# A gated two-layer block on eight cores: both smoothed FFN rows on VectorE, one scale step each, and the up-scale row halved later

### What does this kernel compute?

```python
x = x + tanh(g_xattn[0]) * xattn0(layernorm(x), ctx)
x = x + tanh(g_ffn[0]) * lora_ffn(layernorm(x), A, B, Wr, br)
x = x + tanh(g_xattn[1]) * xattn1(layernorm(x), ctx, Wq, bq, Wk, bk)
x = x + tanh(g_ffn[1]) * ffn1(layernorm(x), ...)

def _dynamic_quant(x, inv_smooth):
    xs = x.astype(float32) * inv_smooth
    scale = maximum(max(abs(xs), axis=-1, keepdims=True) / 127.0, 1e-8)
    q = clip(round(xs / scale), -127.0, 127.0)
    return (q, scale)

# ffn1, x is 128 rows x 1024 per batch
x_flat = x.reshape(-1, 1024).astype(bfloat16)
qg, sg = _dynamic_quant(x_flat, inv_gate)
qu, su = _dynamic_quant(x_flat, inv_up)
gate_out = (qg @ w_gate.T) * sg * s_wgate
up_out = (qu @ w_up.T) * su * s_wup
inter = clip(silu(gate_out) * up_out, -10.0, 10.0).astype(bfloat16)
qi, si = _dynamic_quant(inter, inv_inter)
out = (qi @ w_down.T) * si * s_wdown
```

### Which lines change?

GpSimd no longer multiplies the normalised row with the gate's smoothing vector; VectorE does it, at the head of a new step `codes_g` that also finds the gate's scale. A second new step, `codes_u`, multiplies for up and finds the up scale, so each scale is found by itself over 1024 elements instead of both in one search over 2048. ScalarE's two roundings wait for one scale each. In batches 0 and 1, TensorE transposes the gate's codes ahead of up's, and ScalarE copies them in that order. On VectorE the steps of batch 0 now both stand between `weights.22` and `weights.23`, and `halve.0` moves from behind `weights.17` to behind `weights.23`.

```diff
 tensor:
-project.167-175 turn3.2 project.176-191 turn_u.0 turn_g.0 scores1.2 gate.0 turn_probs1.2 turn3.3 pv1.2 scores1.3 up.0
-turn_u.1 turn_probs1.3 turn_g.1 pv1.3 gate.1 turn_inter.0 down.0 up.1 turn_g.2 turn_u.2 gate.2 up.2 turn_g.3 turn_u.3
+project.167-175 turn3.2 project.176-191 turn_g.0 turn_u.0 scores1.2 gate.0 turn_probs1.2 turn3.3 pv1.2 scores1.3 up.0
+turn_g.1 turn_probs1.3 turn_u.1 pv1.3 gate.1 turn_inter.0 down.0 up.1 turn_g.2 turn_u.2 gate.2 up.2 turn_g.3 turn_u.3
 vector:
-weights.17 halve.0 scores1.0 norm3.2 weights.18 turn_probs1.0 lora.3 pv1.0 weights.19 scores1.1 weights.20 norm3.3
-codes.0 turn_probs1.1 weights.21 pv1.1 weights.22 scales.0 weights.23 codes.1 scales.1 scores1.2 turn_probs1.2 gate.0
-pv1.2 scores1.3 halve.1 silu.0 turn_probs1.3 scale_i.0 pv1.3 codes.2 gate.1 scales.2 down.0 codes.3 scales.3 gate.2
+weights.17 scores1.0 norm3.2 weights.18 turn_probs1.0 lora.3 pv1.0 weights.19 scores1.1 weights.20 norm3.3
+turn_probs1.1 weights.21 pv1.1 weights.22 codes_g.0 codes_u.0 weights.23 halve.0 codes_g.1 codes_u.1 scores1.2 turn_probs1.2 gate.0
+pv1.2 scores1.3 halve.1 silu.0 turn_probs1.3 scale_i.0 pv1.3 codes_g.2 gate.1 codes_u.2 down.0 codes_g.3 codes_u.3 gate.2
 silu.1-2 scale_i.1 gate.3 scale_i.2 silu.3 down.1 scale_i.3 down.2-3
 scalar:
-turn_u.0 turn_g.0 scale_g.1 scores1.2 turn_probs1.2 turn3.3 gate.0 scale_u.1 mean4.2 scores1.3 turn_probs1.3 norm4.2
-turn_u.1 turn_g.1 scale_i.0 mean4.3 turn_inter.0 norm4.3 scale_g.2 scale_u.2 turn_g.2 turn_u.2 gate.1 scale_g.3 gate.2
+turn_g.0 turn_u.0 scale_g.1 scores1.2 turn_probs1.2 turn3.3 gate.0 scale_u.1 mean4.2 scores1.3 turn_probs1.3 norm4.2
+turn_g.1 turn_u.1 scale_i.0 mean4.3 turn_inter.0 norm4.3 scale_g.2 scale_u.2 turn_g.2 turn_u.2 gate.1 scale_g.3 gate.2
 scale_u.3 turn_g.3 turn_u.3 scale_i.1 gate.3 turn_inter.1 scale_i.2 turn_inter.2 scale_i.3 turn_inter.3
 gpsimd:
-load_ffn.1 var3.3 var4.0 codes.0 var4.1 codes.1 gate.0 var4.2 silu.0 codes.2 var4.3 gate.1 codes.3 down.0 gate.2
+load_ffn.1 var3.3 var4.0 var4.1 gate.0 var4.2 silu.0 var4.3 gate.1 down.0 gate.2
 silu.1-2 gate.3 silu.3 down.1-2

@@ gpsimd
-            def codes(b):
-
-                pool.wait_ge(xb_ready.sem, xb_ready.at(b))
-                if b == 0:
-                    pool.wait_ge(row_loaded[0], 16)
-                nc.gpsimd.tensor_tensor(codes_g[b], xb[b], ig_bc, ALU.mult).then_inc(xs_g_done.sem, 1)
@@ scalar, round_g and round_u
-                act.wait_ge(rs_gu.sem, rs_gu.at(b))
+                act.wait_ge(rs_g.sem, rs_g.at(b))
...
-                act.wait_ge(rs_gu.sem, rs_gu.at(b))
+                act.wait_ge(rs_u.sem, rs_u.at(b))
@@ vector
-            def codes(b):
+            def codes_gate(b):
                 v.wait_ge(xb_ready.sem, xb_ready.at(b))
+                if b == 0:
+                    v.wait_ge(row_loaded[0], 16)
+                nc.vector.tensor_tensor(codes_g[b], xb[b], ig_bc, ALU.mult).then_inc(xs_g_done.sem, 1)
+                v.wait_ge(xs_g_done.sem, xs_g_done.at(b))
+                code_scale(codes_g[b], sm[:, b, 11:12], scale_g[b], rscale_g[b], rs_g)
+
+            def codes_up(b):
                 if b == 0:
                     v.wait_ge(row_loaded[1], 16)
                 nc.vector.tensor_tensor(codes_u[b], xb[b], iu_bc, ALU.mult).then_inc(xs_u_done.sem, 1)
-
-            def find_scales(b):
-
                 v.wait_ge(xs_u_done.sem, xs_u_done.at(b))
-                v.wait_ge(xs_g_done.sem, xs_g_done.at(b))
-                code_scale(codes_gu[b], sm[:, b, 11:13], sm[:, b, 14:16], sm[:, b, 17:19], rs_gu)
+                code_scale(codes_u[b], sm[:, b, 12:13], scale_u[b], rscale_u[b], rs_u)
```

More of the change, by code:

```diff
@@ L225, in flamingo_gated_two_layers @@
         qiT = [t.rearrange("p (k t) -> p k t", k=KI) for t in qiT_flat]
-        codes_gu = [t[:, 0:2 * D].rearrange("p (n d) -> p n d", n=2) for t in ffn]
         codes_bits_g, codes_bits_u, inter_bits = ([t.bitcast(BF16)[:, 0::2] for t in ts] for ts in (codes_g, codes_u, xs_i))
@@ L283, in flamingo_gated_two_layers @@
             "low_done", "router_logits", "router_exp", "low_scaled", "low_lo", "lora_out"))
-        xs_g_done, rs_gu, rs_i, xs_u_done, xs_i_done = (event(n) for n in ("xs_g_done", "rs_gu", "rs_i", "xs_u_done", "xs_i_done"))
+        xs_g_done, rs_g, rs_u, rs_i, xs_u_done, xs_i_done = (event(n) for n in ("xs_g_done", "rs_g", "rs_u", "rs_i", "xs_u_done", "xs_i_done"))
         rounded_g, rounded_u, rounded_i = event("rounded_g"), event("rounded_u"), event("rounded_i")
@@ L453, in _ @@
             run("gpsimd", {"var1": lambda b: rsqrt(0, b), "var2": lambda b: rsqrt(1, b), "var3": lambda b: rsqrt(2, b), "var4": lambda b: rsqrt(3, b),
-                 "ctx": split_ctx, "load_ffn": load_ffn, "codes": codes, "gate": scale_gate, "silu": smooth_inter, "down": add_out})
+                 "ctx": split_ctx, "load_ffn": load_ffn, "gate": scale_gate, "silu": smooth_inter, "down": add_out})
         @block.scalar
@@ L1044, in _ @@
                  "turn_probs1": lower_probs(1, "probs1", lambda b: att_bank[b][:, 1, 0:P], inv1, sum1, coef1), "pv1": x3,
-                 "halve": halve, "codes": codes, "scales": find_scales,
+                 "halve": halve, "codes_g": codes_gate, "codes_u": codes_up,
                  "gate": scale_gate, "silu": silu, "scale_i": find_scale_i, "down": scale_down})
```

### What does the profiler show before the change?

The page is one execution under the profiler, slowest core; times in us unless marked ns, Lnnn a source line. Parts: engine busy times, 40 slices in busy tenths (PEclk is TensorE's granted clock), DMA queues, the critical chain, the costliest instruction groups (busy, mean ns, idle before and its releaser), DMA issues.

```text
span 196.4 us, 3057 instructions; the slowest of 8 cores (190.6 to 196.4 us)
## 1 busy us (share of the span) xinstructions
PE 179.1 (91%) x1172; PEld 150.7 (77%) x1172; DVE 130.9 (67%) x224; ACT 110.9 (56%) x194; POOL 55.4 (28%) x65
## 2 busy tenths in 40 slices
PE   7889999999999999999999985999999997887870
PEld 7568889788889888999999974999899774343330
DVE  1268776749682967735746606439999378999864
ACT  5275735462484458535575505277399779777530
POOL 2000150430030431310025000114042046878490
PEclk9999999999999999999999998799999999999999
DMA  6989789785210300447755999999700000020025
GB/s 128 258 330 330 205 279 288 264 256 168 72 58 3 107 0 0 157 167 254 214 134 121 154 204 201 259 206 170 229 2 5 0 0 0 2 81 29 0 107 213
DMA packets 12590, 27.76 MB, mean 141 GB/s; under 512 B 1696, under 2 KB 4768, under 8 KB 12576
## 3 DMA queue, kind: packets, MB, share of 16 engines
q1 hardware_dynamic: 9968, 24.43, 39.1%
q0 software_dynamic: 2608, 3.15, 11.8%
HBM read 28.62 MB, written 2.10 MB: 156 GB/s over the span
## 4 chain that ended last, share of the span: by engine, by line
PE 53%; SPq 13%; DMA 12%; DVE 12%; ACT 5%; issue 2%; POOL 1%; DVEq 0%; ACTq 0%
PE kg L656 9%; PE kg L650 9%; PE kg L653 9%; DMA ctxT_raw<-in_s_wup_dram 7%; SPq L339 5%; DMA ctx_raw<-in_ctx_dram 5%; PE double L798 4%; PE single L715 3%; DVE sm L990 3%; SPq L336 2%; DVE kT_room L998 2%; PE double L756 2%; PE single L682 2%; PE double L662 2%; PE double L694 2%
## 5 line engine op out<-in xcount | busy, mean ns | idle before, releaser
L650 PE MATMUL kg<-kT_parts,w_parts 128*128 128x256 f32 x128 | 37.5, 293 | 0.0
L656 PE MATMUL kg<-kT_parts,w_parts 128*128 128x256 f32 x128 | 36.5, 285 | 0.0
L653 PE MATMUL kg<-kT_parts,w_parts 128*128 128x256 f32 x128 | 36.4, 285 | 0.0
L852 DVE TENSOR_TENSOR w_parts<-w_raw,w_parts 128x1024 fp32r<-128x1024 f32 x22 | 26.8, 1220 | 10.1 <-ACT w_parts L488 10.0
L650 PE MATMUL kg<-ctxT_parts,w_parts 128*128 128x512 f32 x64 | 26.7, 417 | 1.3 <-ACT w_parts L466 1.3
L488 ACT ACTIVATE w_parts<-w_raw 128x1024 fp32r<-128x1024 f32 x22 | 23.2, 1054 | 4.7 <-PE kg L656 3.9
L653 PE MATMUL kg<-ctxT_parts,w_parts 128*128 128x512 f32 x64 | 25.2, 394 | 0.2 <-DVE ctxT_parts L858 0.2
L656 PE MATMUL kg<-ctxT_parts,w_parts 128*128 128x512 f32 x64 | 25.2, 394 | 0.0
L650 PEld LDWEIGHTS kg<-kT_parts,w_parts 128*128 128x128 f32 x128 | 24.9, 195 | 0.3
L653 PEld LDWEIGHTS kg<-kT_parts,w_parts 128*128 128x128 f32 x128 | 24.8, 194 | 0.3
L656 PEld LDWEIGHTS kg<-kT_parts,w_parts 128*128 128x128 f32 x128 | 24.7, 193 | 0.0
(11 more groups left out here) (195 smaller groups left out, 375.8 us busy)
## 6 DMA issues: line engine op xcount, KB each, us to landing
w_raw<-in_w_chunks_dram SPq DMA_DIRECT2D x22, 512.0 KB, 6.6
ctxT_raw<-in_ctx_T_dram SPq DMA_DIRECT2D x8, 256.0 KB, 9.3
xs<-in_x_dram SPq DMA_DIRECT2D x4, 512.0 KB, 11.9
ctx_raw<-in_ctx_dram SPq DMA_DIRECT2D x4, 512.0 KB, 8.3
out_dram<-xs SPq DMA_DIRECT2D x8, 256.0 KB, 2.1
w_raw<-in_w_chunks_dram SPq DMA_DIRECT2D x4, 256.0 KB, 7.7
wuT<-in_w_up_T_dram POOLq DMA_DIRECT2D x1, 1024.0 KB, 19.6
wdT<-in_w_down_T_dram POOLq DMA_DIRECT2D x1, 1024.0 KB, 29.0
```

What stands on the lines that cost most here:

```text
L650: nc.tensor.matmul(bank, w_hi[:, i % 2, k, :], of_hi, start=(k == 0), stop=False)
L653: nc.tensor.matmul(bank, w_hi[:, i % 2, k, :], of_lo, start=False, stop=False)
L656: ins = nc.tensor.matmul(bank, w_lo[:, i % 2, k, :], of_hi, start=False, stop=(k == KD - 1))
L852: nc.vector.tensor_tensor(w_lo[:, i % 2, :, :].rearrange("p k m -> p (k m)"), w_raw[:, i % RAW, :], w_hi[:, i % 2, :, :].rearrange("p k m ...
```

### What were the times without the change?

| what | value |
|---|---|
| median of 3 runs (lowest to highest) | 198.3 us (197.55 to 198.75) |
| profiled execution, span of the slowest core | 196.4 us (core 1) |
| busy share of core 1: PE, DVE, ACT, POOL | 91%, 67%, 56%, 28% |
| chain that ended last, by engine | PE 53%, SPq 13%, DMA 12%, DVE 12%, ACT 5% |
| in it, the load of `s_wup` | 7% |

### What was predicted before the run?

Limits: VectorE's load wait near 119 us, saturated TensorE from 132 to 150 us, VectorE from 164 us. Terms -3.0 + 2.4 + 1.0 + 2.8 = +3.2 gave 201.5 us, range 198.4 to 204.3.

### What happened to the run time?

Change in run time: +3.2%.

| kernel | median, us (lowest to highest) | ratio to before, 95% interval |
|---|---|---|
| before, timed beside it | 197.55 (196.84 to 198.75) | 1 |
| changed | 204.62 (202.98 to 204.89) | 1.0316 (1.0269 to 1.0363) |

The change makes the kernel slower by about 6 us by the ratio (7.1 us between the two medians), nearly twice the 3.2 us that were forecast; the median lies 0.3 us above the top of the range. The profiled execution took 202.98 us.

What follows compares the result with a forecast made beforehand.

Steps and rivals of the forecast that it cites:

- The halving: Near 119 us: moving it removes the slowest core's 4.9 us loss; core 2 then ends last, so the kernel gains about 3.0.
- The stall at the last weight split: Near 147 us: two smoothed rows and two searches before weights.23 end its split near 149.4; TensorE stalls about 2.4 us.
- The clock drop behind that stall: After TensorE's stall near 147 us the clock may drop again; 1.0 us counted as an expected share.
- The tail: From 164 us VectorE limits; GpSimd's smoothing share moves onto it, so silu.1 and the work behind move by 2.8 us.
- the way to no loss that the forecast named as the strongest: All cores gain 4.9 us, no clock drop, half the tail's delay hidden: 197.2 us; faster 0.12, within 0.5% 0.12.

### Why the forecast had the direction and half the size

**The main cause.** The kernel got slower because VectorE got more work in the two places where TensorE or the end of the kernel waits for it, and gave back less than it cost. Per batch the gate product of 1.22 us and a second scale step moved into its queue, and the up product of batch 0 moved to just ahead of the last weight split. There TensorE then waited 2.5 to 3.0 us, and the stretch between VectorE's additions of the attention's output for batches 1 and 2 (pv1.1 and pv1.2) grew from 17.0 to 19.8 us or more on every core. From the same addition of batch 3 (pv1.3) to the last SiLU it is 22.6 us or more where it was 19.2. Clock drops behind these waits added about 1.5 us in the first place and 1.4 us in the second, on the cores that had them. With only the tail put back, the changed kernel took 200.30 us, level with the kernel before at 200.26 us on the same chip (ratio 0.9989, 0.9950 to 1.0028), and 19.1 us for that way to the last SiLU. What that kernel keeps beside the moved halving is the work ahead of the weight split, and the halving moved alone has a ratio of 0.9809 (0.9742 to 0.9876); the rest, 1.8%, is the price of that place.

**The halving: right.** The forecast was a gain of 3.0 us by not waiting for the row's load. With the halving moved alone the kernel went from 200.26 to 196.48 us, ratio 0.9809 (0.9742 to 0.9876). VectorE's wait of 5.7 us for the load, TensorE's of 3.2 us and the clock of 0.68 behind it are gone from the trace. That the gain belongs to the slowest core by more than to the others was seen rightly: in the kernel before, seven cores lost between 0.2 and 3.2 us of TensorE there, and in the changed kernel all eight need 3.9 us from the weight split to the maximum behind it, where they needed 4.0 to 7.3.

**The stall at the last weight split: right, near in size.** The forecast had 2.4 us, the trace has 2.5 us on six cores, 2.8 and 3.0 on the two others, where ScalarE's part of the split before it waited for the load of its chunk and began 0.3 and 0.5 us later. With the split put one step earlier the wait vanished, but 1.7 of the 2.8 us by which the stretch had grown stayed, since VectorE then came late to the maximum of scores1.2. The order of the steps is thus only part of the cost; the amount of work on VectorE is the rest.

**The clock drop behind that stall: too small for the core that counts.** It was given 1.0 us as an expected share. Three of eight cores had it in the profiled execution (granted clock 0.83 over 140 to 150 us). Two of them took 21.3 us from pv1.1 to pv1.2 where four cores with the same 2.5 us wait and a full clock took 19.8, so a drop costs 1.5 us. The time is that of the slowest core, and the slowest, core 2, had the drop. An expected value over cores is the wrong number for a maximum over cores.

**The tail: the step that failed.** The forecast counted VectorE's queue alone, 2.8 us. The queue cost more, since GpSimd's addition of batch 0's output ran beside one product, which took 1.86 us: VectorE's scaling of batch 2's gate product starts 14.9 us after pv1.3 (179.21 - 164.32) where it was 11.3 (175.89 - 164.59), so 3.6 us. What was not counted is the loop behind it. ScalarE's tanh of batch 2 waits for that late step and stands ahead of the rounding of batch 3, so TensorE waits 2.81 us instead of 0.95, its clock halves, the gate product of batch 3 takes 3.51 us instead of 1.90, and VectorE waits 1.31 us for it. On the slowest core the stretch grew by 4.8 us (24.05 against 19.25), 2.0 more than forecast. With twelve extra products in that wait, all eight cores took 22.6 us, so 3.4 us is the cost of the queue and up to 1.4 us that of the clock.

**The sum.** Between the slowest core of each kernel the spans differ by 4.5 us: 5.2 us are gained up to pv1.1 (4.9 forecast for that core, of which 3.0 were counted, as another core was expected to end last), 4.6 us are lost from there to pv1.2 (3.4 forecast, wait and clock together), 4.8 us in the tail (2.8 forecast), and 0.3 us are lost ahead of all of it. Both losses were put too low, the tail's by most; the larger gain hides part of that. Of the way to no loss that the forecast named as the strongest, the gain of 4.9 us came for the slowest core, but clock drops followed and no part of the tail's delay was hidden.

The shares can be read from the rows. From the start of a search to the start of the next step it takes 1.53 us over 1024 elements (141.28 - 139.75) and 2.61 us over 2048 (145.46 - 142.85), so the second scale step costs 2 x 1.53 - 2.61 = 0.45 us per batch and the gate product 1.25 us (139.75 - 138.50). For the two batches of the tail that is 3.4 us, what the trace shows where the clock holds.

**What GpSimd's quiet gave.** A product on VectorE took 3.19 us beside GpSimd's own and takes 1.22 us alone. The rows of the kernel before, core 1, GpSimd and VectorE:

```profile
135.00 2.17 POOL L433 TENSOR_TENSOR kT_room<-kT_room,ctxT_raw 128x1024 f32<-128x1024 bf16 x1 [4.34 <-ACT kT_room L565]
135.07 3.19 DVE L998 TENSOR_TENSOR kT_room<-kT_room,ctxT_raw 128x1024 f32<-128x1024 bf16 x1
...
145.97 2.71 POOL L433 TENSOR_TENSOR ctx_room<-ctx_room,ctxT_raw 128x1024 f32<-128x1024 bf16 x1 [1.75 <-ACT ctx_room L565]
146.58 3.19 DVE L998 TENSOR_TENSOR ctx_room<-ctx_room,ctxT_raw 128x1024 f32<-128x1024 bf16 x1
```

For batches 0 and 1 this saved 2 x 1.97 = 3.9 us of VectorE time, more than the 2.4 us of the two gate products. It did not help enough: the first of the slow products had run while VectorE would otherwise have waited for TensorE, near 135 us, and taking it away shortened the stretch up to pv1.1 by 0.3 us only (19.1 against 19.4 us on cores with a full clock). The new steps stand where VectorE has no such slack. The Trainium skill, on its page "GPSIMD Engine Reference", section "Key points", says that GpSimd shares its SBUF interfaces with VectorE and contends with VectorE instructions that have two SBUF inputs; the 3.19 against 1.22 us agrees.

**What stays open.** The first comparison gives 1.0316 (1.0269 to 1.0363). The changed kernel and the kernel before, timed once more on a later chip, give 1.0181 (1.0092 to 1.0269). On that chip the granted clock is below full already before 60 us, on stretches where the first profile has it full, and the thirteen runs of the kernel before range from 198.21 to 203.22 us; whether the loss itself is smaller there is not shown, and there is no profile of the kernel before from it. In the first comparison the slowest cores' spans differ by 4.5 us and the median times by 7.1; the profiled execution of the changed kernel was the shortest of five, and the others were not traced. So the traces account for 4.5 us of the loss, and what the rest is stays open. From the runs on the later chips the parts come to -1.9% for the halving, about +1.4% to +1.8% for the head, that is the work ahead of the last weight split, and +1.9% to +2.3% for the tail, each with an uncertainty near 1%.

### What carries over to other kernels?

Before work is moved onto an engine, ask of each place where it lands who waits for the step behind it there: the product that took 3.19 us near 135 us, where VectorE would have waited anyway, cost 0.3 us there, and products of 1.22 us just ahead of a step that feeds TensorE cost nearly their full length, and more where the clock fell. Follow a delay once round the loop: a late VectorE step held ScalarE, which held TensorE, whose slower product held VectorE. A change of several parts should be timed in parts; here one moved halving alone made the kernel 1.9% faster and was hidden in a change that made it slower.

### What did the runs show of the hardware?

In the first comparison TensorE's granted clock fell in the tail behind waits of 2.8 us in seven of eight cores and held in the eighth. Ahead of the last weight split it fell on two cores and held on four behind waits of 2.5 us, held behind one of 2.8 us and fell behind one of 3.0 us. In the kernel before it fell on two cores behind waits of 2.0 us and held on another behind 1.7 us. The same wait of the same kernel thus can cost either nothing more or about 1.5 us. At the lower level (1.2 instead of 2.4 GHz) the eight products of 512 columns took 3.51 us instead of 1.90. The Trainium skill, on its page "TensorE: Matmul & The Clock Gate", section "What's actually happening", tells of a gate that passes half of the clock pulses when the engine has been idle; the products at either level agree. Waits are not all of it: on a later chip, with the halving moved alone, the granted clock was 0.81 from 128 to 140 us on two cores whose TensorE was busy for all of these 12 us. Twelve unused products in the tail's wait kept the clock at full on all eight cores.
